# Six sets of four unread products on TensorE around the last maxima ahead of the first scores

## The diff under test

A new function issues four bf16 products, one for each of the four column tiles of 32, each 96 rows by 32 columns against 96 rows by 512 columns, both operands being keys of group 0. They go to bank TP (bank 0), which nobody reads at that time. It is called behind the last two tiles of FIRST, behind the turned rows of block 0 and the two tiles of maxima after them, and behind the last tile of SECOND: six times, 24 products. `BUSY_STEPS` is an empty list, so the two calls in the loop over the steps are never made.

```diff
+BUSY_STEPS = [s for s in range(0, 0) if all(s - f not in (0, 1, 2) for f in FIRST_STEP[1:])]
...
+        def stay_busy(bank, cols, start):
+
+            for h in range(HG):
+                pe.matmul(ps[h * COLS:(h + 1) * COLS, bank, cols], kst[0:KROWS, h, 0:COLS], kst[0:KROWS, h, cols],
+                          start=start, stop=start, skip_group_check=True)
+
...
         keys_queries_values(3, (2,))
         for item in FIRST[6:]:
             bank_of_maxima(item)
+            stay_busy(TP, slice(0, GTOK), True)
         keys_queries_values(3, (3,), SECOND[:1])
         for item in [("rows", 0)] + SECOND[1:3]:
             bank_of_maxima(item)
+            stay_busy(TP, slice(0, GTOK), True)
         keys_queries_values(3, (4,), SECOND[3:5])
         for item in SECOND[5:]:
             bank_of_maxima(item)
+            stay_busy(TP, slice(0, GTOK), True)
         pe.wait_ge(x2_ok, TILES)
         pe.wait_ge(ones_in, 16)
         for s, (n, kb) in enumerate(STEPS):
...
             for item in BESIDE[s]:
                 bank_of_maxima(item)
+                if s in BUSY_STEPS:
+                    stay_busy(OV, slice(QB, GTOK), False)
...
             for item in BESIDE[s + 1]:
                 bank_of_maxima(item)
+                if s + 1 in BUSY_STEPS:
+                    stay_busy(OV, slice(QB, GTOK), False)
```

## The computation

```python
x = x + linear_attention(layernorm(x), W_q, W_k, W_v, W_o)      # 16 heads of 64, no softmax
x = x + ffn(layernorm(x), weight, disha)
x = x + attention(layernorm(x), wq, bq, wk, bk, wv, bv, wo, bo) # 16 heads of 16, rotary, causal
x = x + ffn(layernorm(x), weight, disha)
# attention, x is (2, 2048, 256) float32
scores = einsum('bnqh,bnkh->bnqk', q, k) / sqrt(16)
scores = where(causal, scores, finfo.min)
out = einsum('bnqk,bnkh->bnqh', softmax(scores), v) @ wo + bo
```

## Where the time went without the edit

| what | value |
|---|---|
| time, median of 3 runs | 254.72 us (254.6 to 254.76) |
| profiled execution: span of its slowest core (core 3) | 253.9 us |
| spans of the eight cores | 249.0 to 253.9 us |
| TensorE (PE) busy | 233.6 us, 92% |
| VectorE (DVE) busy | 168.8 us, 66% |
| ScalarE (ACT) busy | 135.2 us, 53% |
| chain that ended last | PE 53%, DVE 20%, SP's queue 10%, DMA 8%, ACT 5% |
| tiles of maxima, PE, L1052 | 640 products, 49.0 us, 353 ns each |
| their reductions, DVE, L803 | 116, 71.1 us, 649 ns each |

### One profiled run, no edit

One profiled execution on the slowest core, in us unless ns is written; L12 is line 12 of the kernel. 1 busy time (PEld: TensorE's weight loads), 2 busy tenths in 40 slices (PEclk: granted clock), 3 DMA queues, 4 the chain that ended last, 5 costly groups with the idle time before them and its releaser, 6 DMA issues.

```text
span 253.9 us, 6568 instructions; the slowest of 8 cores (249.0 to 253.9 us)
## 1 busy us (share of the span) xinstructions
PE 233.6 (92%) x2527; PEld 155.3 (61%) x2527; DVE 168.8 (66%) x444; ACT 135.2 (53%) x224; POOL 79.8 (31%) x105
## 2 busy tenths in 40 slices
PE   1999969999999999899879888999999999999995
PEld 1797548888749586545436554665555555566554
DVE  3741330378936799787798999979989978532223
ACT  4585220012485573853445554566776676757762
POOL 4003000000006074796998632363122221212210
PEclk9999997999999999999999999999999999999999
DMA  6999981000000271831732720300000000000002
GB/s 167 267 262 293 267 289 76 17 4 0 3 1 0 68 193 52 223 88 37 188 92 68 194 58 22 89 3 3 3 3 3 0 3 3 4 0 4 3 0 83
DMA packets 21136, 19.87 MB, mean 78 GB/s; under 512 B 8050, under 2 KB 20082, under 8 KB 20978
## 3 DMA queue, kind: packets, MB, share of 16 engines
q1 hardware_dynamic: 21070, 19.45, 27.7%
q10 hardware_dynamic: 36, 0.00, 0.0%
HBM read 10.37 MB, written 0.52 MB: 43 GB/s over the span
## 4 chain that ended last, share of the span: by engine, by line
PE 53%; DVE 20%; SPq 10%; DMA 8%; ACT 5%; issue 3%; DVEq 0%; ACTq 0%
PE ps L969 12%; PE ps L1109 11%; PE ps L1052 10%; PE ps L1125 9%; DVE pm L803 7%; DMA region_k<-in_wq_a 6%; SPq L323 4%; PE ps L1186 3%; DVE region_p L768 3%; PE ps L948 2%; DVE ps L800 2%; PE ps L1025 2%; DVE region_p L780 1%; PE ps L1031 1%; DVE region_p L776 1%
## 5 line engine op out<-in xcount | busy, mean ns | idle before, releaser
L665 ACT ACTIVATE region_p<-ps 128x1024 f32<-128x1024 f32 (+3 forms) x96 | 69.1, 772 | 41.4 <-PE ps L1109 41.4
L803 DVE TENSOR_REDUCE pm<-ps 128x1 f32<-128x512 f32 (+2 forms) x116 | 71.1, 649 | 9.4 <-PE ps L1052 7.0
L1052 PE MATMUL ps<-region_k,qst 96*32 96x512 bf16 (+3 forms) x640 | 49.0, 353 | 6.3 <-DVE pm L803 3.4
L465 POOL TENSOR_TENSOR region_p<-region_p,seen 128x128 int32<-128x128 int32 x64 | 28.5, 455 | 74.7 <-ACT region_p L665 74.6
L1109 PE MATMUL ps<-qst,region_k 98*128 98x256 bf16 (+7 forms) x384 | 38.5, 242 | 0.9 <-ACT region_p L665 0.4
L1125 PE MATMUL ps<-region_p,vu 128*17 128x256 f32 (+7 forms) x768 | 38.3, 317 | 0.0
L1109 PEld LDWEIGHTS ps<-qst,region_k 98*128 98x128 bf16 x384 | 29.3, 97 | 13.2 <-ACT region_p L665 5.3
L1052 PEld LDWEIGHTS ps<-region_k,qst 96*32 96x32 bf16 x640 | 13.9, 94 | 25.7 <-DVE pm L803 12.3
L1125 PEld LDWEIGHTS ps<-region_p,vu 128*17 128x17 f32 x768 | 19.9, 97 | 15.5 <-issue 1.8
L800 DVE CUSTOM_DVE_ANT_0 ps<-ps,masks 128x128 f32<-128x128 f32 (+3 forms) x44 | 21.5, 495 | 3.6 <-PE ps L1052 3.1
L418 POOL TENSOR_TENSOR region_p<-region_p,region_r 128x1024 f32<-128x1024 f32 x4 | 9.5, 2366 | 41.7 <-ACT region_p L530 41.7
(11 more groups left out here) (133 smaller groups left out, 290.8 us busy)
## 6 DMA issues: line engine op xcount, KB each, us to landing
region_k<-hml SPq DMA_DIRECT2D x24, 256.0 KB, 3.2
region_r<-in_rope SPq DMA_DIRECT2D x1, 2048.0 KB, 19.7
x<-in_x SPq DMA_DIRECT2D x3, 512.0 KB, 8.5
qst<-hml SPq DMA_DIRECT2D x24, 64.0 KB, 2.8
region_k<-in_wvT_a SPq DMA_DIRECT2D x1, 1024.0 KB, 14.1
region_k<-in_wkT_a SPq DMA_DIRECT2D x1, 1024.0 KB, 15.2
region_k<-in_woT_a SPq DMA_DIRECT2D x1, 1024.0 KB, 17.7
region_k<-in_wq_a SPq DMA_DIRECT2D x4, 256.0 KB, 11.4
```

The costliest lines, as they stand in the source:

```text
L465: pool.tensor_tensor(tile, tile, seen[:, :].unsqueeze(1).to_broadcast([P, HG, OT]), ALU.mult).then_inc(hid_ok, 1)
L665: act.activation(prob[:, s % SLOTS_P, :, off:], ps[:, bank:bank + 2, :].rearrange("p b (h t) -> p (b h) t", t=QB)[:, :, off:], ACT.Exp, sc ...
L803: dve.tensor_reduce(to, bank[:, 0:keys], AX.X, ALU.max).then_inc(mx_done, 1)
L1052: last = pe.matmul(ps[h * COLS:(h + 1) * COLS, bank, 0:keys], qst[0:KROWS, u * HG + h, (j * GT + a) * OT:(j * GT + a + 1) * OT], kst[0:KRO ...
```

## Expected

TensorE was taken to set the pace where the change acts; 0.55 us for the first two fills plus 0.27 for the last, less 0.1 slack, made about 0.7 us, giving 255.4 us, range 252.8 to 256.3 us.

## Timing with the edit

Run time went up by 0.55%.

The changed kernel takes 255.33 us (median of 20 runs, 253.19 upwards), the kernel before 254.31 us beside it. The ratio is 1.0055, 95% interval 1.003 to 1.008: slower by 0.55%, about 1.4 us (0.3% to 0.8%); the two medians lie 1.0 us apart. The forecast was 255.4 us and slower.

A forecast was written before the change was run, and what follows sets the result against it.

The forecast's parts named there:

- The first two sets lie on a gapless stretch and are paid in full, 0.55 us: Behind the last two tiles of the first unit, on TensorE's chain without gaps: two fills make everything 0.55 us later.
- The three sets around the turned row fill idle time and cost nothing: Around block 0's turned rows, mostly where TensorE idles 0.52 us for VectorE's row of maxima: three fills cost nothing.
- The last set is paid, 0.27 us less up to 0.1 us of slack: Ahead of the first scores: one fill delays the tiles beside them by 0.27 us, less up to 0.1 us of slack.
- Everything behind moves along, nothing is given back: Behind the last fill, VectorE's reductions, the queue's copies and the rest move with the delay; nothing is given back later.
- The clock is left as it was: Fills end 12 us ahead of core 0's drop at 138 to 142 us; core 3's at 38 to 44 is unreachable.
- The rival: Fills keep full clock through first scores on the slowest core: about 253.0 us; faster by over 0.2% had chance 0.30.

## Looking back

### Why the prediction was right, and the step that it left out

The change puts six sets of four unread products on TensorE around the last tiles of maxima; it was forecast to make the kernel slower, 255.4 us, and it did: 255.33 us, ratio 1.0055 (1.003 to 1.008).

**The main cause is the two sets behind the last tiles of the first unit.** These tiles (the list FIRST) complete the maxima that the first row is turned from. The two sets stand ahead of the turning of that row and delay it by 2 x 0.22 = 0.44 us, on a stretch where TensorE has no gap. On the odd cores (1, 3, 5, 7) that is 0.44 us of TensorE's time. On the even cores (0, 2, 4, 6) the row then lands too late: TensorE waits 0.5 us for its transfer, and with all six sets the first scores come 1.25 us later than before (0.64 us on the odd ones). With these two sets alone the kernel was slower by 0.4% (ratio 1.004, 1.0005 to 1.0074), and the stretch from the queries' products of the last group to the first scores grew from 9.1 to 9.5 us on the odd and 10.3 us on the even cores. With the other four alone it was 9.3 us on all cores, and the time could not be told from that of before (1.0011, 0.9977 to 1.0045). With all six, but the first two moved behind the turning of the row, it was 9.3 us as well (0.9983, 0.9945 to 1.0022). So it is where they stand that costs, not that there are 24 more products.

Point by point:

- *The first two sets lie on a gapless stretch and are paid in full, 0.55 us.* The mechanism was right. The size was a little off: a set takes 0.22 us, not 0.27, so 0.44 us. The 0.27 was half of the 0.55 us that two tiles of maxima took on the chain; back to back, sets of 512 columns start every 0.22 us. The Trainium skill's page "TensorE: Matmul & The Clock Gate", section "Part 3: Packing small matmuls", says that products in different tiles of the array run at the same time and that a pack lasts about as long as one product plus some 4 ns for each further one. This trace agrees: a product is listed with 379 ns and a whole set of four with 0.39 us, and as sets overlap as well, one adds 0.22 us to the stretch it stands in.
- *The three sets around the turned row fill idle time and cost nothing.* Right. The idle time of 0.5 us for the row is gone in the trace of after, and with those three and the last one alone the stretch grew by 0.22 us, the last one's share.
- *The last set is paid, 0.27 us less up to 0.1 us of slack.* Right on the odd cores, 0.64 us in all against a forecast of about 0.7; the set costs its whole 0.22 us ahead of the scores. On the even ones it is hidden behind the transfer: the stretch is 10.3 us with it and 10.3 us without it.
- *Everything behind moves along, nothing is given back.* Nearly. Cores at full clock take 127.4 to 127.5 us from the first scores to the end, 127.5 to 128.1 before.
- *The clock is left as it was.* Right. Between 138 and 150 us the granted clock falls on some cores of either kernel, some 16 us and more behind the last set (the forecast said 12). Over many executions 25% of the cores had a mean clock under 0.995 with the change and 28% without it. The rival, that full clock through the first scores takes time off the slowest core, falls with this: in 26 of 29 executions the slowest core still had such a clock, against 44 of 49 before.
- *What was left out: the transfer of the row.* The forecast took the row of maxima for something that TensorE waits for only once, at VectorE. Its transfer to the queries was not in the sum, as no core waited for it before. On the even cores it had 0.6 to 0.7 us to spare before the change, by the landings marked in the trace, so a delay of 0.44 us alone would not have reached the scores. But the transfer fell back by more: counted from the queries' products its last packets ran 1.5 us later. Of these, 0.44 us are the row's, 0.34 us are ScalarE's first issue (1.56 us in place of 1.22 us), and with the remaining 0.7 us goes a change of order, as ScalarE's second issue now ends 0.1 us behind the sync queue's issue of a 256 KB copy of keys instead of 0.6 us ahead of it. In the kernel after the row is ready at 118.05 us on core 0, the issue takes 1.56 us, the transfer lands 3.12 us later, and the scores begin at 122.92 us. This is 0.6 us more on half of the cores, and since the time is that of the slowest core, it weighs more than half. Even cores at full clock became longer by 1.16 us, odd ones by 0.63 us; the slowest core by 1.14 us on the average. That the delay of the row brings this wait about is shown; how it grows from 0.44 us to 1.5 us is read from the traces, and no run changed the issues or their order alone.

The forecast of 255.4 us came so close to 255.33 partly by chance: it added 0.7 us to 254.72, the median of three runs, where 20 runs of the kernel before gave 254.31 us and the change costs about 1.0 to 1.4 us. Set against 254.72 us, the sum of 0.7 us is 0.27%, and 0.55% was measured: the difference is mainly the transfer of the row.

### What to carry to other kernels

Filler work is free only where the engine idles, and ahead of a short step that starts a transfer it is the dearest: it delays the whole tail of issue and landing. Put it behind the step that feeds the transfer. When work is added, follow not only the waits that the trace shows but the transfers that land up to about 1 us ahead of their reader, and look at what else is issued at that moment: here a delay of 0.44 us moved a transfer by 1.5 us. And where inputs and clock scatter single executions by 1 to 4 us, compare the cores over a stretch between two anchors in the work, which here came out within 0.1 us.

### What the runs showed of the hardware

- ScalarE's issue of a small transfer took longer when the sync queue's began at the same moment. With the sync queue's issue 0.4 us behind it, ScalarE's first issue for the row took 1.22 us on an even core; with both at once it took 1.47 to 1.56 us. On odd cores it was about 1.1 us and 1.23 to 1.29 us. The sync queue's issues took 0.67 to 0.69 us in both cases. The Trainium skill's page "DMA: Bandwidth & Descriptors", section "Issuing engines are not separate DMA queues", says that issuing from several engines at once saves only the sequencer's time for the issue. In this trace that saving was 0.1 to 0.3 us smaller with both together. That the coincidence itself makes the issue longer was not tried alone; in all profiles the two go together.
- A small transfer whose issue ended about 0.1 us behind that of a 256 KB copy in another queue ran its packets 9.2 to 9.4 us behind the queries' products of the last group, against 7.7 to 7.9 us where its issue ended 0.6 us ahead of the copy's (even cores, kernels after and before). On the odd cores after the change its issue ended 0.15 us and more ahead of the copy's, and the packets ran by 8.2 us. The same order and the same late landing stand on all 16 even cores of the four profiles of kernels with the first two sets, and on none of the other 40 cores; the order was not varied alone.
- Even and odd cores differ: with the first two sets in place the four even cores waited for the row's transfer and the four odd ones did not, in each of the four profiles of kernels that have them. Even cores issue more slowly, 1.22 against 1.1 us before, and so only they fall behind the copy. Why they do stays open.
- A fall of the granted clock between 138 and 150 us cost 3.3 us where it stood at 0.54 to 0.59, mostly at the lower of the two levels, 1.2 GHz (130.95 us from the first scores to the end, 127.65 without it), and 1.5 us where the mean was 0.85 (129.0 us). About one core in four had a mean clock under 0.995, with the change and without it. The profiles of this document show 17 such cores; on 16 of them the fall began between 137 and 143 us.
